# Two masked slots of attention become VectorE products; layer norm's chain moves to slot 10

## The chip, the cores and the metric

One NeuronCore of a Trainium2 chip runs the whole program. The metric is the device time of one execution in microseconds (us). Its engines work side by side and meet at semaphores: TensorE (PE; its weight loads are listed apart as PEld), VectorE (DVE), ScalarE (ACT), GpSimd (POOL), and the queues that issue DMAs (SPq for SyncE's).

## The reference

A graph attention layer with an additive log-adjacency, then a top-2 mixture of experts, both on a layer norm and with a residual:

```python
x: [16, 512, 128]   adj: [16, 512, 512]   8 heads of 16, 8 experts, hidden size 341
q, k, v  = heads of layernorm(x) @ Wq.T, Wk.T, Wv.T
scores   = q @ k.T / 4 + log(adj + 1e-06)
attn     = softmax(scores)
x        = x + (attn @ v) @ Wo.T + bo
y        = layernorm(x)
top2     = top_k(softmax(y @ router.T), 2)          # gates: the two, normalised
x        = x + sum over the two experts e of gate_e * (silu(y @ w1_e.T) * (y @ w3_e.T)) @ w2_e.T
```

Since exp(s + log(a + 1e-6)) is exp(s) * (a + 1e-6), the adjacency can enter in two ways: as a mask added to the scores in PSUM before the exponential, or as a product with the exponentials behind it.

## The kernel before

Four stages follow each other: projections of all 16 graphs (to about 80 us), attention with output projection, second layer norm and routing (to about 710 us), the experts over 72 blocks of 256 rows, and the sum of both choices. The change touches attention alone.

Attention runs one **window** per graph b, `body(b, ...)`, on every engine; each engine has the same windows, and semaphores join them. A window has 16 **slots** s. A slot handles one pair of heads against one tile of 128 keys: g = s // 8 is the group of four heads, s % 8 // 2 is the key tile (0 to 3), s % 2 the pair. In a slot, in this order:

- PE (function `tensor`) computes the scores of two heads (L1058, two matmuls into the two banks `ST`), then, for the next graph, raw scores for its row maxima (L1072, two matmuls into `SM`, two buffers). In even slots it then adds the values product (L1018) of the two slots that lie four back, so `values(6)` stands in slot 10 and needs the finished weights of slots 6 and 7. Odd slots carry small work: router L1087 in slot 1, a turn of the maxima L1027 in 3 and 11, turns L1032 in 5 and 13, L1105 in 7, the output projection L1111 in 9, ranks L1120 in 11, the turn of the normed rows L1148 in 15.
- ACT (`scalar`) takes two exponentials (L796), one for each head, and then what its list has for the slot. It works through its list in order. PE may overwrite a bank of `ST` only when the exponential of that bank in the slot before is done.
- The weights of a slot then need the adjacency. In `POOL_SLOTS` (2, 3, 6, 7, 10, 11, 14, 15; key tiles 1 and 3) GpSimd multiplies (L690), in `DVE_SLOTS` (5, 13) VectorE does (L967), and in the six **masked slots** (0, 1, 4, 8, 9, 12) PE adds the log of the adjacency to the scores ahead of them (L1052, four matmuls: two heads, high and low part of the mask).
- DVE (`vector`) takes the row maxima of `SM` (L960, the reduce) in each slot; PE's slot s needs the reduce of slot s - 2. Between the reduces stand its small steps, in an order written out by hand: logits in slot 1 (`shift_logits`, on which ACT's router exponential in slot 2 waits), choices in 3 to 6, `low_part` in 3 and 10, `normalise` in 4 and 12, `split_log` in 6 (L842, the low part of the mask), residual and norm statistics in 9 and 10, `norm_shift` in 12.
- POOL (`gpsimd`) has its eight products, eight scatters of rows of graph b - 3 to memory by expert (L700, indirect DMAs, slots 0, 1, 4, 4, 5, 5, 8, 9), and once a window adds 1e-6 to key tiles 1 and 3 (L714). It too works in order.

The mask of the next graph is built on ACT in slots 4 and 5 (`log_mask`, L770 and L773) over key tiles 0 and 2. The second layer norm of graph b - 1 runs as statistics (DVE, 9 and 10), the inverse root (ACT `invert`, slots 11 and 12), `norm_shift` (DVE, 12), and `norm` (ACT, four passes L756 in slot 13, which waits for `norm_shift`). Graphs 4 to 13 run in a hardware loop of two windows.

## Time and profile before

| | us |
|---|---|
| median of 3 runs | 1067.48 |
| lowest and highest | 1062.83, 1068.44 |
| the profiled execution | 1064.56 |
| its span, first to last instruction | 1062.8 |
| TensorE's mean granted clock in it | 0.923 |
| busy: PE, DVE, ACT, POOL | 892.1, 808.3, 561.7, 680.7 |

The table's busy times are sums over the whole span. They don't tell which engine sets the end in attention, since there every engine waits for another at some point of each window; for that one window has to be read on each engine's timeline.

### The profile page before, as it was taken

To read this page: it belongs to the slowest core of one execution; us is meant where nothing else is said; L and a number is where in the kernel's file an instruction comes from. 1 tells how busy PE (TensorE), PEld (TensorE's weight loads), DVE (VectorE), ACT (ScalarE), POOL (GpSimd) and SP (SyncE) were. 2 spreads that over 40 slices of the span, in tenths; PEclk is the share of its full clock that TensorE was granted. 3 is DMA by queue.
4 is the path that set the end of the run, shared out by engine and by line. 5 is a ranking of instruction groups with operands and counts; after the bars stand their busy time and mean duration, and the time that the engine had idled before them with its cause. 6 is when DMAs were issued, how large, how long until landed. Compare 5 with 4: busy or idle time off the path is not lost. (4 is left out here: it accounts for less than half of the span.)

```text
span 1062.8 us, 21786 instructions
## 1 busy us (share of the span) xinstructions
PE 892.1 (84%) x5634; PEld 556.6 (52%) x5634; DVE 808.3 (76%) x1791; ACT 561.7 (53%) x1181; POOL 680.7 (64%) x479
## 2 busy tenths in 40 slices
PE   5866999999989988999899989618999999999800
PEld 3542334444444443444344434218999999999800
DVE  7968768888778778777887783247888988998746
ACT  6541646777666667675767676403333333333334
POOL 4540656687788788877887888652555555555534
PEclk9995879999999999999999999758999999999955
DMA  5985122134223331323132210036777777777367
GB/s 180 331 278 183 64 77 94 52 101 111 86 61 105 90 100 55 113 88 95 60 114 85 71 61 19 25 118 197 217 215 215 223 216 213 218 221 218 124 223 255
DMA packets 76740, 148.13 MB, mean 139 GB/s; under 512 B 17312, under 2 KB 38560, under 8 KB 74656
## 3 DMA queue, kind: packets, MB, share of 16 engines
q1 hardware_dynamic: 68000, 129.73, 40.9%
q0 software_dynamic: 8704, 17.97, 4.8%
q8 instruction: 16, 0.26, 0.1%
q14 instruction: 20, 0.16, 0.1%
HBM read 106.99 MB, written 40.13 MB: 138 GB/s over the span
## 5 line engine op out<-in xcount | busy, mean ns | idle before, releaser
L690 POOL TENSOR_TENSOR weights<-weights,adj_T 128x1024 f32<-128x1024 f32 x128 | 306.2, 2415 | 124.6 <-ACT weights L796 123.3
L796 ACT ACTIVATE weights<-psum 128x512 f32<-128x512 f32 x512 | 277.7, 595 | 185.4 <-PE psum L1058 183.9
L960 DVE TENSOR_REDUCE minus_max<-psum 128x2 f32<-128x1024 f32 x256 | 307.9, 1218 | 78.4 <-PE psum L1072 76.9
L1239 POOL DMA_INDIRECT outs_by_choice<-block_out,row_of_result x144 | 158.7, 1102 | 141.7 <-issue 61.0
L1058 PE MATMUL psum<-q_stack,k_stack 50*128 50x512 f32 x512 | 163.3, 515 | 21.3 <-ACT weights L796 19.7
L1355 PE MATMUL psum<-block_T_parts,w_parts 128*128 128x256 f32 x1296 | 175.8, 290 | 4.1 <-DVE block_T_parts L1266 2.9
L1355 PEld LDWEIGHTS psum<-block_T_parts,w_parts 128*128 128x128 f32 x1296 | 160.7, 192 | 13.4 <-DVE block_T_parts L1266 8.1
L700 POOL DMA_INDIRECT rows_by_expert<-xn,row_index x128 | 136.8, 1069 | 34.5 <-issue 31.6
L1018 PE MATMUL psum<-weights,v_pad 128*32 128x512 f32 x1024 | 141.8, 627 | 16.1 <-POOL weights L690 16.0
L1058 PEld LDWEIGHTS psum<-q_stack,k_stack 50*128 50x128 f32 x512 | 63.3, 189 | 169.6 <-ACT weights L796 114.1
L1072 PE MATMUL psum<-k_stack,q_stack 48*128 48x512 f32 x512 | 130.8, 442 | 11.7 <-DVE minus_max L960 8.8
L1052 PE MATMUL psum<-log_adj_T,four_ident 128*128 128x512 f32 x384 | 124.2, 448 | 6.4 <-ACT weights L796 5.4
L1383 ACT COPY block_T<-psum 128x256 f32<-128x256 f32 x72 | 26.8, 372 | 181.5 <-PE psum L1344 174.8
L1368 PE MATMUL psum<-weights 128*128 128x128 f32 x864 | 108.4, 275 | 0.6 <-DVE weights L1296 0.6
L1368 PEld LDWEIGHTS psum<-weights 128*128 128x128 f32 x864 | 102.1, 192 | 0.8 <-DVE weights L1296 0.7
L1052 PEld LDWEIGHTS psum<-log_adj_T,four_ident 128*128 128x128 f32 x384 | 67.3, 202 | 55.8 <-ACT weights L796 44.5
L1296 DVE TENSOR_TENSOR weights<-weights,psum 128x768 f32<-128x768 f32 x72 | 68.7, 954 | 3.1 <-ACT weights L1391 2.6
L1072 PEld LDWEIGHTS psum<-k_stack,q_stack 48*128 48x128 f32 x512 | 56.8, 199 | 18.8 <-DVE minus_max L960 12.9
L1391 ACT ACTIVATE weights<-psum 128x768 f32<-128x768 f32 x72 | 58.7, 816 | 2.0 <-PE psum L1355 2.0
L1018 PEld LDWEIGHTS psum<-weights,v_pad 128*32 128x32 f32 x1024 | 20.5, 110 | 65.1 <-issue 38.5
L1470 DVE SCALAR_TENSOR_TENSOR results_of_choices<-results_of_choices,gates 128x128 f32<-128x128 f32 x64 | 28.1, 500 | 24.2 <-ACT results_of_choices L1460 24.1
L1344 PE MATMUL psum<-ident,block_rows 128*128 128x128 f32 x144 | 28.0, 277 | 20.1 <-DMA block_rows<-rows_by_expert 20.1
(143 smaller groups left out, 1062.9 us busy)
## 6 DMA issues: line engine op xcount, KB each, us to landing
qk_parts_dram<-weights SPq DMA_DIRECT2D x16, 1024.0 KB, 5.0
adj_T<-adjT SPq DMA_DIRECT2D x16, 1024.0 KB, 5.1
w_block<-w SPq DMA_DIRECT2D x36, 384.0 KB, 3.2
weights<-w SPq DMA_DIRECT2D x72, 192.0 KB, 2.6
weights<-w SPq DMA_DIRECT2D x36, 384.0 KB, 3.4
q_stack<-qk_parts_dram SPq DMA_DIRECT2D x192, 64.0 KB, 2.2
k_stack<-qk_parts_dram SPq DMA_DIRECT2D x192, 64.0 KB, 2.2
block_rows<-rows_by_expert SPq DMA_DIRECT2D x72, 130.0 KB, 3.0
```

Source lines behind the costliest of these rows:

```text
L690: pool.tensor_tensor(ex[:, s % RING, :, :], ex[:, s % RING, :, :], adj[:, u, s % HALF // 2, :].unsqueeze(1).to_broadcast([P, 2, NODES]), A ...
L700: pool.indirect_dma_start(rows_d[:, :], bass.IndirectOffsetOnAxis(ap=pos2[:, cu, t, k:k + 1], axis=0), xn[:, cu, t, :], None).then_inc(sca ...
L796: act.activation(ex[:, s % RING, h, :], ST[h], ACT.Exp, scale=DH ** -0.5).then_inc(exp_ready, 1)
L960: dve.tensor_reduce(mx[:, 2 * (1 - u) + g, col:col + HALF + 1:HALF], SM[s % 2], AX.X, ALU.max, negate=True).then_inc(max_done, 1)
L1018: last = pe.matmul(OT[32 * head:32 * head + 32, :], vp[:, vu, t, g * GROUP + head, :], ex[:, (s + j // 2) % RING, j % 2, :], start=(t == 0 ...
L1052: pe.matmul(ST[h], ident4[:, :], mask[:, u, part, kt // 2, :], start=(part == 0), stop=False)
L1058: pe.matmul(ST[h], ks[row:row + ROWS + SHIFTS, buf, pair, kt * P:(kt + 1) * P], qs[row:row + ROWS + SHIFTS, buf, pair, :], start=not maske ...
L1072: last = pe.matmul(SM[s % 2][:, h, :], qs[row:row + ROWS, buf, pair, qt * P:(qt + 1) * P], ks[row:row + ROWS, buf, pair, :], start=True, s ...
L1239: pool.indirect_dma_start(outs_d[:, :], bass.IndirectOffsetOnAxis(ap=dest[:, q, t:t + 1], axis=0), yr[:, q, t, :], None).then_inc(y_out[q] ...
L1296: dve.tensor_tensor(hid[:, q % 2, :, :], act1[:, q % 2, :, :], H[q % 2][:, :, BLOCK:2 * BLOCK], ALU.mult).then_inc(hid_ready, 1)
L1355: last = pe.matmul(H[q % 2][:, t, a * BLOCK:(a + 1) * BLOCK], w13_parts[:, q % 2, w, c:c + P], xT_parts[:, q % 2, x, :], start=(i == 0), s ...
L1368: last = pe.matmul(Y[:, t2 * P:(t2 + 1) * P], hid[:, (q - 1) % 2, t, t2 * P:(t2 + 1) * P], w2[:, (q - 1) % DEEP, t, :], start=(t == 0), st ...
```

## The change

- `DVE_SLOTS` becomes (0, 1, 8, 9): four products on VectorE (key tile 0) in the place of two. By `PRODUCT_AT` they stand at (slot, half) (1, 0), (1, 1), (10, 0) and (10, 1) of DVE's list, each behind the reduce of that slot.
- The masked slots that are left are 4, 5, 12 and 13, all on key tile 2, so the mask holds one tile; ACT's two logarithms and DVE's `split_log` handle 512 columns instead of 1024.
- POOL adds 1e-6 in slot 1 of the graph's own window, behind the second scatter and ahead of its first product, no longer in slot 5 of the window before.
- ACT's two `invert` steps both stand in slot 10, DVE's `norm_shift` at (10, 1), and ACT's `norm` is cut into halves in slots 12 and 13. PE's wait ahead of L1148 counts both halves.

```diff
-DVE_SLOTS = (5, 13)
+DVE_SLOTS = (0, 1, 8, 9)
+PRODUCT_AT = {(1, 0): 0, (1, 1): 1, (10, 0): 8, (10, 1): 9}
+MASK_TILE = 2
...
-                if maxima and s == 5:
-                    wait_alone(pool, m, adj_loaded[v], 16 * nv + 16)
-                    pool.tensor_scalar(adj[:, v, 1::2, :], adj[:, v, 1::2, :], ADJ_EPS, 1.0,
+                if scores and s == 1:
+                    wait_alone(pool, m, adj_loaded[u], 16 * n + 16)
+                    pool.tensor_scalar(adj[:, u, 1::2, :], adj[:, u, 1::2, :], ADJ_EPS, 1.0,
                                        ALU.add, ALU.mult).then_inc(adj_ready, 1)
...
-                act.activation(mask[:, u, 0, :, :], adj[:, u, 0::2, :], ACT.Ln, bias=eps[:, 0:1])
+                act.activation(mask[:, u, 0, :], adj[:, u, MASK_TILE, :], ACT.Ln, bias=eps[:, 0:1])
...
-                if s == 13 and tail:
-                    norm(b - 1, n - (1 - u), 1 - u)
+                if s in (12, 13) and tail:
+                    norm(b - 1, n - (1 - u), 1 - u, s - 12)
...
-                if s in (11, 12) and tail:
-                    invert(b - 1, s - 11)
+                if s == 10 and tail:
+                    invert(b - 1, 0)
+                    invert(b - 1, 1)
...
-                    if half == 1 and scores and s in DVE_SLOTS:
-                        if s == DVE_SLOTS[0]:
+                    if scores and (s, half) in PRODUCT_AT:
+                        at = PRODUCT_AT[s, half]
+                        if at == DVE_SLOTS[0]:
                             wait_alone(dve, m, adj_loaded[u], 16 * n + 16)
-                        wait_alone(dve, m, exp_ready, EXPS * b + 2 * s + 2)
+                        wait_alone(dve, m, exp_ready, EXPS * b + 2 * at + 2)
...
+                    if tail and (s, half) == (10, 1):
+                        norm_shift(b - 1)
...
-                elif s in MASK_SLOTS:
-                    pe.wait_ge(exp_ready, EXPS * vb + 2 * s + 2)
+                elif s in DVE_SLOTS:
                     pe.wait_ge(made_dve, N_DVE * vb + DVE_SLOTS.index(s + 1) + 1)
```

VectorE at the start of a window, before (slots 0 to 3; L960 is the reduce, L898 and L902 are `shift_logits`, L910 and L913 the first choice):

```order
L960 TENSOR_REDUCE minus_max<-psum 128x2 x2
L898 TENSOR_REDUCE minus_max_logit<-psum 128x4
L902 TENSOR_TENSOR router_probs<-psum,minus_max_logit 128x32
L960 TENSOR_REDUCE minus_max<-psum 128x2 x2
L910 TENSOR_REDUCE prob_sum<-router_probs 128x4
L913 MAX top_probs<-router_probs 128x8 x4
L850 TENSOR_TENSOR minus_max_parts<-psum,minus_max_parts 16x128
```

The same place of the changed kernel, whose line numbers are three higher (L971 is the product):

```order
L963 TENSOR_REDUCE minus_max<-psum 128x2 x2
L971 SCALAR_TENSOR_TENSOR weights<-adj_T,weights 128x1024
L901 TENSOR_REDUCE minus_max_logit<-psum 128x4
L971 SCALAR_TENSOR_TENSOR weights<-adj_T,weights 128x1024
L905 TENSOR_TENSOR router_probs<-psum,minus_max_logit 128x32
L963 TENSOR_REDUCE minus_max<-psum 128x2 x2
L913 TENSOR_REDUCE prob_sum<-router_probs 128x4
```

Two products now stand ahead of the second step of `shift_logits`.

VectorE in slots 9 to 11, before (L872 is the residual, L879 and L884 the statistics, L850 `low_part`, L941 and L947 `pick_rows`):

```order
L872 TENSOR_TENSOR x_all<-psum,x_all 128x512
L879 BN_STATS ln_stats<-x_all 128x6 x4
L960 TENSOR_REDUCE minus_max<-psum 128x2
L884 BN_AGGR ln_mean_var<-ln_stats 128x2 x4
L850 TENSOR_TENSOR minus_max_parts<-psum,minus_max_parts 16x128
L960 TENSOR_REDUCE minus_max<-psum 128x2
```

And in the changed kernel (L892 is `norm_shift`, L853 `low_part`):

```order
L875 TENSOR_TENSOR x_all<-psum,x_all 128x512
L882 BN_STATS ln_stats<-x_all 128x6 x4
L963 TENSOR_REDUCE minus_max<-psum 128x2
L971 SCALAR_TENSOR_TENSOR weights<-adj_T,weights 128x1024
L887 BN_AGGR ln_mean_var<-ln_stats 128x2 x4
L971 SCALAR_TENSOR_TENSOR weights<-adj_T,weights 128x1024
L892 SCALAR_TENSOR_TENSOR ln_minus_mean_rstd<-ln_mean_var,ln_rstd 128x4
L853 TENSOR_TENSOR minus_max_parts<-psum,minus_max_parts 16x128
L963 TENSOR_REDUCE minus_max<-psum 128x2
```

Both products and `norm_shift` have come in between the reduces of slots 10 and 11, one product ahead of the variance that ACT waits for.

ScalarE from slot 9 on in the changed kernel (L798 are the exponentials, L736 and L740 `invert`, L758 the halves of `norm`):

```order
L798 ACTIVATE weights<-psum 128x512 x4
L736 ACTIVATE ln_log_var<-ln_mean_var,ln_eps 128x4
L740 ACTIVATE ln_rstd<-ln_log_var 128x4
L798 ACTIVATE weights<-psum 128x512 x2
L730 CAST minus_max_parts<-psum 16x128
L726 COPY values_T<-psum 128x512
L798 ACTIVATE weights<-psum 128x512 x2
L758 ACTIVATE xn<-x_all,ln_minus_mean_rstd,ln_rstd 128x128 x2
```

The inverse root now stands ahead of the exponentials of slot 11, where it stood behind them.

GpSimd over one window, before (L700 scatters, L690 products, L714 the added 1e-6):

```order
L700 DMA rows_by_expert<-xn,row_index 67840x130 x2
L690 TENSOR_TENSOR weights<-weights,adj_T 128x1024 x2
L700 DMA rows_by_expert<-xn,row_index 67840x130 x4
L714 TENSOR_SCALAR adj_T<-adj_T 128x2x512
L690 TENSOR_TENSOR weights<-weights,adj_T 128x1024 x2
```

And in the changed kernel:

```order
L702 DMA rows_by_expert<-xn,row_index 67840x130 x2
L715 TENSOR_SCALAR adj_T<-adj_T 128x2x512
L692 TENSOR_TENSOR weights<-weights,adj_T 128x1024 x2
L702 DMA rows_by_expert<-xn,row_index 67840x130 x4
L692 TENSOR_TENSOR weights<-weights,adj_T 128x1024 x2
```

The added 1e-6 has moved from behind the products of slots 2 and 3 to ahead of them.

## Rows read from the trace of the kernel before

**Rows 1.** Stretches: length, busy PE, PEld, DVE, ACT, POOL, clock, DMA, GB/s.

```profile
367.00:403.00 36.00, 33.00 (x199) 14.72 (x201) 29.05 (x56) 25.09 (x54) 29.77 (x18) 1.00 0.31 90
```

**Rows 2.** PE's timeline (start, length, what, idle before): ends of four windows.

```profile
243.01 0.66 PE L1148 MATMUL psum<-ident,xn 128*128 128x128 f32 x4
...
388.25 0.66 PE L1148 MATMUL psum<-ident,xn 128*128 128x128 f32 x4
...
423.41 0.66 PE L1148 MATMUL psum<-ident,xn 128*128 128x128 f32 x4
...
638.86 0.66 PE L1148 MATMUL psum<-ident,xn 128*128 128x128 f32 x4
```

**Rows 3.** PE's timeline: slots 15, 8, 9 and the values product of slot 10.

```profile
350.42 0.98 PE L1058 MATMUL psum<-q_stack,k_stack 50*128 50x512 f32 x2 [1.18 <-ACT weights L796]
...
369.82 1.18 PE L1052 MATMUL psum<-log_adj_T,four_ident 128*128 128x512 f32 x4
370.93 0.51 PE L1058 MATMUL psum<-q_stack,k_stack 50*128 50x512 f32 x2
...
371.61 1.06 PE L1018 MATMUL psum<-weights,v_pad 128*32 128x512 f32 x8
372.60 1.20 PE L1052 MATMUL psum<-log_adj_T,four_ident 128*128 128x512 f32 x4
...
377.53 1.06 PE L1018 MATMUL psum<-weights,v_pad 128*32 128x512 f32 x8 [1.31 <-POOL weights L690]
```

**Rows 4.** POOL's timeline of one window.

```profile
350.92 4.69 POOL L690 TENSOR_TENSOR weights<-weights,adj_T 128x1024 f32<-128x1024 f32 x2 [2.94 <-ACT weights L796]
355.77 1.01 POOL L700 DMA_INDIRECT rows_by_expert<-xn,row_index  x1
...
360.76 4.72 POOL L690 TENSOR_TENSOR weights<-weights,adj_T 128x1024 f32<-128x1024 f32 x2 [2.72 <-ACT weights L796]
...
368.21 1.82 POOL L700 DMA_INDIRECT rows_by_expert<-xn,row_index  x1 [0.30 <-issue]
...
371.36 1.33 POOL L714 TENSOR_SCALAR adj_T<-adj_T 128x1024 f32<-128x1024 f32 x1
372.77 4.71 POOL L690 TENSOR_TENSOR weights<-weights,adj_T 128x1024 f32<-128x1024 f32 x2
```

**Rows 5.** DVE's timeline of one window.

```profile
349.40 1.21 DVE L967 SCALAR_TENSOR_TENSOR weights<-adj_T,weights 128x1024 f32<-128x1024 f32 x1
350.54 2.36 DVE L960 TENSOR_REDUCE minus_max<-psum 128x2 f32<-128x1024 f32 x2
354.72 1.23 DVE L960 TENSOR_REDUCE minus_max<-psum 128x2 f32<-128x1024 f32 x1 [1.83 <-PE psum L1072]
358.17 1.23 DVE L960 TENSOR_REDUCE minus_max<-psum 128x2 f32<-128x1024 f32 x1 [2.22 <-PE psum L1072]
...
370.56 1.21 DVE L842 TENSOR_TENSOR log_adj_T<-log_adj_whole,log_adj_T 128x1024 fp32r<-128x1024 f32 x1
```

**Rows 6.** ACT's timeline: norm in slot 13, what follows, and the first logarithm.

```profile
348.24 1.65 ACT L756 ACTIVATE xn<-x_all,ln_minus_mean_rstd,ln_rstd 128x128 f32 x4 [0.78 <-DVE ln_minus_mean_rstd L889]
349.79 2.25 ACT L796 ACTIVATE weights<-psum 128x512 f32<-128x512 f32 x4
...
364.55 1.15 ACT L770 ACTIVATE log_adj_T<-adj_T,adj_eps 128x1024 fp32r<-128x1024 f32 x1
```

**Rows 7.** Timelines of POOL and of DVE in the window of graph 0.

```profile
118.07 5.72 POOL L690 TENSOR_TENSOR weights<-weights,adj_T 128x1024 f32<-128x1024 f32 x2 [3.34 <-ACT weights L796]
```

```profile
118.54 3.00 DVE L842 TENSOR_TENSOR log_adj_T<-log_adj_whole,log_adj_T 128x1024 fp32r<-128x1024 f32 x1
```

**Rows 8.** Two stretches, PE alone: busy (instructions), clock, DMA, GB/s.

```profile
354.00:356.00 2.00, 2.00 (x12) 0.50 0.48 137
62.00:64.00 2.00, 0.00 (x0) 1.00 0.28 102
```

**Rows 9.** PE's timeline: mask matmuls at the start of graph 1.

```profile
140.56 2.08 PE L1052 MATMUL psum<-log_adj_T,four_ident 128*128 128x512 f32 x4
```

32 lines of the change are left out of this document (15 added, 17 removed).

## The prediction

> **What bounds the kernel now.** I read the stage's busy sums first, then one window on each engine's timeline, and last the waits that end on PE, since PE's order ties the others together. In a stretch of about one window PE is busy 33.0 of 36 us, POOL 29.8, DVE 29.1, ACT 25.1 [rows 1]. The time that counts is the period of a window: eleven windows from 243.01 to 638.86 take 395.85 us, 35.99 us each, and an undisturbed one takes 423.41 - 388.25 = 35.16 us [rows 2]. The neighbours of such a window are about 1.5 us longer, because PE runs a few us of them at the lower of its two clocks (0.50, which is 1.2 GHz, at 354 to 356 us) [rows 8].
>
> PE waits at two places of a window worth naming [rows 3]: 1.18 us in slot 15 for an exponential, and 1.31 us in slot 10 for POOL's products of slots 6 and 7. The first comes from layer norm: ACT waits 0.78 us for DVE's shift, then spends 1.65 us on norm, while the scores of slot 14 lie ready [rows 6]. The second says that POOL is as late as PE. POOL's row of work shows it: after its products of slots 14 and 15 and two scatters it waits 2.72 us for the exponential of slot 2, and from then on it never waits until the products of slot 7 end at 377.48 [rows 4]. So of PE's work, what lies between slots 0 and 2 and between slots 10 and 14 sets the period; what lies between slots 3 and 10 does not, for POOL's unbroken row runs beside it.
>
> **The change, part by part.** A mask group takes 370.93 - 369.82 = 1.11 us of PE; scores and maxima of a slot 371.61 - 370.93 = 0.68, a values product 372.60 - 371.61 = 0.99 [rows 3]. Six groups become four: 2.22 us less PE work in a window. But by place: the groups of slots 0 and 1 (2.22 us) leave the part that counts, those of 8 and 9 (2.22) the part that POOL covers; slot 5 gets one there at no cost, slot 13 one (1.11 us) in the part that counts.
>
> POOL then sets the period, and its loop is the sum. From the end of slot 14's exponentials: two products 4.7, two scatters 2.4 (each 1.0 with gaps of 0.15 to 0.3), the moved addition 1.33 + 0.1, two products 4.7, four scatters 4.9, two products 4.7 [rows 4], together 22.8 us. In before the four scatters took 5.8, since one of them, beside DVE's product of slot 5, took 1.82 instead of 0.96. DVE's products of slots 0 and 1 now fall on the first two scatters, so I put 0.9 of it back: 23.7. Taking the addition out of slot 5 is thus worth nothing: it moves into time in which POOL waited, but that waiting ends anyway, and the loop keeps it.
>
> On this term the Trainium skill speaks otherwise ("SBUF — State Buffer", "Who interferes with whom"): a VectorE instruction with two SBUF inputs takes only the read side of the port pair that it shares with GpSimd, while the descriptors of a GpSimd DMA need the write side, so a scatter should not be slowed. The row of 1.82 us beside a product says that it is. By the page the term would be 0 and the time about 11 us lower than mine.
>
> The rest of the loop runs from the end of the products of slot 7 to the end of slot 14's exponentials; it took 350.92 + 36.8 - 377.48 = 10.2 us before (36.8 is the longer of two neighbouring periods, 2 x 35.99 - 35.16). Now DVE's product of slot 8 stands between the reduce of slot 10 and the variance. DVE's row up to there is long (below), and POOL's product of slot 7 is still running when it comes. What then happens a row of graph 0 shows: a DVE instruction with two SBUF operands that begins 0.47 us into a POOL product takes 3.00 instead of 1.21, so it starts when POOL's product ends, and POOL's next waits for it (5.72 instead of 4.7) [rows 7]. So: product 1.14 (the pitch, 350.54 - 349.40 [rows 5]), variance 0.3 (estimate), both inversions 0.5 (estimate, two tiny ACT steps), one exponential 0.55 (four take 2.25 [rows 6]), semaphores 0.1: PE's slot 12 starts 2.6 us after POOL's product. Then slot 12 with mask and values 2.8, slot 13 with mask and turn 2.4, slot 14's scores and exponentials behind half of norm (0.8) 2.2: 10.0 us. One mask group more is paid for by the layer norm chain: its 0.78 us of wait and half of its 1.65 us leave slot 13. The second DVE product and `norm_shift` lie beside PE's slot 12 and cost nothing; ACT's first half of norm must also wait for the scatters of slots 8 and 9 to land, which I expect just in time (0 to 0.4 us, in the range).
>
> A second loop comes to nearly the same. DVE waited 1.83 and 2.22 us for PE at the reduces of slots 0 and 1 [rows 5]; two products of 1.14 eat most of this, with up to 0.4 us for POOL's product of slot 15. They stand ahead of `shift_logits`, so ACT's router exponential, and behind it the exponentials of slot 3, come some 1.4 us later than PE could use them, and PE stalls in slot 4. Counted from slot 0's scores by the pitches above: `shift_logits` ends at 6.7, slot 4 begins at 7.6, and PE's turn in slot 5, for which DVE's `normalise` waits, ends at 12.8. From there DVE has no pause: six reduces of 1.14, the split (0.6 instead of 1.21 [rows 5]), the product 1.14, and about 3.0 of small steps (an estimate from their few tenths each), 11.6 together. It has the variance 24.4 us into the window, against 24.6 by POOL's products. That is why removing POOL's work alone would not help. Its total rises from about 28 us by 2.28 less 0.6 to 29.7.
>
> ACT's two logarithms halve (1.15 to about 0.6 each [rows 6]); ACT is not late there, so 0.
>
> Period: 23.7 + 10.0 = 33.7, and 33.9 with the small waits above. I add 0.8 for stretches at the lower clock, the mean of before (35.99 - 35.16): 34.7. The gain is 1.3 us in each of the 12 windows of graphs 3 to 14: 15.5 us. Outside them POOL has no scatters or no maxima are taken. Before graph 0: split halved, 0.6. Graph 0 starts at the low clock, where a mask group takes 2.0 (seen at graph 1 [rows 9]): two groups less, less what DVE needs, 2.5. Graph 1 starts at the low clock behind a DVE stall that may go: 1.5 (between 0 and 4). Graph 2 is at DVE's loop: 0. Graph 15: one mask more behind POOL: -0.5. Sum: 19.6 us. Against the profiled execution's 1064.56 that is 1045; the median lies 2.9 above it, so I give 1048.
>
> **Rivals.** (1) All of PE's saving shows: 2.22 of masks and the 1.18 of slot 15 leave each window. It needs POOL's loop to be shorter than my 33.9, say with no slowed scatter and exponentials of slot 11 on time. Against it: POOL's rows sum to 22.8 before any wait. 12 x 3.4 + 4.1 outside = 45 less: 1022; half way, 1035.
>
> (2) The clock. My period has PE idle for about 3 us in slot 10, where it was 1.31. After a stall of 1.18 us before, PE ran low about every second window. If it now runs low for some 3 us in slots 11 to 13 of every window, that part counts in full: 1.7 instead of 0.8, and with a second such stretch 2.5. Gain 0.4 or -0.4 a window: 1059 to 1068. Against it: in the projections PE is idle for 2 us and more and keeps the full clock [rows 8].
>
> (3) Slower: the shared port turns. If DVE reaches slot 8's product while POOL is in the product of slot 6, not 7 (2.2 us earlier by my table), it takes the turn between them: POOL's product of slot 7, and so PE's slot 10, comes 1.14 us later, and the product of slot 9 does the same to the next. Two turns on POOL's loop are 2.3 us, a period of 37.0: 12 x 1.0 longer, less 4.1 outside: 1075, more if the clock falls too. For it: DVE's and POOL's loops are within 1 us of each other. The Trainium skill (same page and section) has the pair as an exclusive lock held for a whole instruction; rows 7 agree.
>
> That the masks don't leave PE can't be: the order of the instructions shows it.
>
> **How the numbers follow.** My forecast 0.50 (1038 to 1060), (1) 0.12, (2) 0.20, (3) 0.18. A change under 0.5% (5.3 us) can't be told from none. Faster: 0.48 + 0.12 + 0.08 = 0.68; same: 0.02 + 0.12 + 0.02 = 0.16; slower 0.16. The range leaves out half of (1) and half of (3) and ends at 1034 and 1076.
>
> **What would show it.** Right: POOL's products of slots 2 and 3 follow the addition with no wait for ACT; PE waits 2.5 to 3 us for POOL in slot 10 and nothing in slot 15; PE stalls about 1 us before slot 4; L971 at slot 8 lasts longer than 1.21; the period is 33.9 between clock dips. Wrong: POOL waits for exponentials in slots 2 or 6 (PE or DVE sets the pace), or POOL's pairs take 5.8 instead of 4.7 (rival 3), or the clock is below 1 at slots 11 to 13 (rival 2).

## The result, and the profile after

The changed kernel takes 1083.24 us (median of 4 runs, 1078.48 to 1085.67) against 1067.96 (4 runs, 1062.83 to 1072.17) of the kernel before: a ratio of 1.014, 95% interval 1.008 to 1.020. It is slower by 15 us, where 1048 was forecast with a range up to 1076. The profiled execution took 1085.29 us, its span 1083.5; that of before took 1064.56. So 20.7 us are to be found between the two traces. Where a run below has two medians, the one in brackets is that of its fast executions alone, as are all ratios; an execution more than 1.5% above the fastest of its kernel counts as slow.

Lines of the page of the kernel after: the busy times, PE's clock in 40 equal slices of the span, and the group of DVE's products (busy us, mean ns | idle before, releaser):

```profile
PE 883.5 (82%) x5506; PEld 547.1 (50%) x5506; DVE 866.6 (80%) x1823; ACT 548.2 (51%) x1181; POOL 680.3 (63%) x479
...
PEclk9995598788888999999999999657999999999955
...
L971 DVE SCALAR_TENSOR_TENSOR weights<-adj_T,weights 128x1024 f32<-128x1024 f32 x64 | 91.7, 1436 | 1.0 <-ACT weights L798 1.0
```

And the clock of the kernel before:

```profile
PEclk9995879999999999999999999758999999999955
```

Both dip early (slices 4 to 6 of the kernel before, 4 and 5 of the kernel after; 9 stands for 90% or more of full speed). The kernel after is at 7 or 8 tenths in slices 7 to 13 (162 to 352 us) as well, and at 9 from there almost to the end of the stage: this points to the windows up to graph 5. A product of DVE lasts 1436 ns on average where an undisturbed one lasts 1.21 us, so some of them are held up.

**Where the time goes, window by window.** PE's timeline, ends of windows of the kernel after (graphs 1, 2, 4, 5, 6, 14 and 15), as in [rows 2]:

```profile
180.05 0.66 PE L1151 MATMUL psum<-ident,xn 128*128 128x128 f32 x4
...
227.10 0.66 PE L1151 MATMUL psum<-ident,xn 128*128 128x128 f32 x4
...
305.67 0.66 PE L1151 MATMUL psum<-ident,xn 128*128 128x128 f32 x4
...
347.61 0.66 PE L1151 MATMUL psum<-ident,xn 128*128 128x128 f32 x4
...
381.48 0.66 PE L1151 MATMUL psum<-ident,xn 128*128 128x128 f32 x4
...
653.87 0.66 PE L1151 MATMUL psum<-ident,xn 128*128 128x128 f32 x4
...
690.50 0.66 PE L1151 MATMUL psum<-ident,xn 128*128 128x128 f32 x4
```

The nine windows of graphs 6 to 14 take 653.87 - 347.61 = 306.3 us, 34.03 each; before they took 36.0 each, so 17.7 us are gained, 6 us more than the 11.7 forecast for them (1.3 each). All of it and more is lost elsewhere, by the same rows of both traces: 5.7 us up to the end of graph 1 (180.05 against 174.4), 13.5 in graph 2 (47.0 against 33.5), 0.4 in graph 3, 7.4 in graph 4 (43.1 against 35.7), 5.7 in graph 5 (41.9 against 36.2), 2.0 in graph 15 and some 3.6 behind the last window.

**A window that went as forecast.** POOL, PE and ACT in the window 347.61 to 381.48 of the kernel after (timeline: start, length, what, idle before and releaser), which answers to [rows 3, 4]:

```profile
346.97 4.71 POOL L692 TENSOR_TENSOR weights<-weights,adj_T 128x1024 f32<-128x1024 f32 x2 [5.96 <-ACT weights L798]
...
353.14 1.03 POOL L702 DMA_INDIRECT rows_by_expert<-xn,row_index  x1 [0.30 <-issue]
353.37 1.21 DVE L971 SCALAR_TENSOR_TENSOR weights<-adj_T,weights 128x1024 f32<-128x1024 f32 x1
354.24 1.24 POOL L715 TENSOR_SCALAR adj_T<-adj_T 128x1024 f32<-128x1024 f32 x1
355.66 4.73 POOL L692 TENSOR_TENSOR weights<-weights,adj_T 128x1024 f32<-128x1024 f32 x2 [0.18 <-POOL adj_T L715]
...
370.41 1.07 PE L1021 MATMUL psum<-weights,v_pad 128*32 128x512 f32 x8 [1.83 <-POOL weights L692]
370.86 1.22 DVE L971 SCALAR_TENSOR_TENSOR weights<-adj_T,weights 128x1024 f32<-128x1024 f32 x1
372.40 0.30 ACT L736 ACTIVATE ln_log_var<-ln_mean_var,ln_eps 128x4 f32<-128x4 f32 x1 [2.93 <-DVE ln_mean_var L887]
373.39 2.35 DVE L892 SCALAR_TENSOR_TENSOR ln_minus_mean_rstd<-ln_mean_var,ln_rstd 128x4 f32<-128x4 f32 x1
373.47 1.22 PE L1055 MATMUL psum<-log_adj_T,four_ident 128*128 128x512 f32 x4 [0.95 <-ACT weights L798]
380.84 2.37 POOL L692 TENSOR_TENSOR weights<-weights,adj_T 128x1024 f32<-128x1024 f32 x1 [2.78 <-ACT weights L798]
```

POOL's row runs unbroken from 346.97 to the end of slot 7's products at 370.35, 23.4 us where 23.7 were reckoned; the tail to 380.84 is 10.5 where 10.0 were. PE waits 1.83 us for POOL in slot 10 (2.5 to 3 were expected) and no longer in slot 15. Over the whole window PE's clock is full (stretch, length, busy PE, clock, DMA, GB/s):

```profile
346.00:382.00 36.00, 32.30 (x200) 1.00 0.32 89
```

**A long window.** The window of graph 4 (262.6 to 305.7) of the kernel after, timeline of SP's queue, ACT, PE, DVE and POOL:

```profile
265.77 3.73 SPq L178 DMA_DIRECT2D k_stack<-qk_parts_dram  x6
...
269.98 0.35 SPq L643 DMA_DIRECT2D adj_T<-adjT  x1
...
276.16 0.72 ACT L772 ACTIVATE log_adj_T<-adj_T,adj_eps 128x512 fp32r<-128x512 f32 x1 [2.90 <-DMA adj_T<-adjT]
...
277.42 0.98 PE L1061 MATMUL psum<-q_stack,k_stack 50*128 50x512 f32 x2 [1.66 <-ACT weights L798]
...
280.13 5.52 DVE L845 TENSOR_TENSOR log_adj_T<-log_adj_whole,log_adj_T 128x512 fp32r<-128x512 f32 x1
...
280.40 4.69 POOL L692 TENSOR_TENSOR weights<-weights,adj_T 128x1024 f32<-128x1024 f32 x2
...
286.84 0.52 PE L1075 MATMUL psum<-k_stack,q_stack 48*128 48x512 f32 x2 [3.45 <-DVE minus_max L963]
...
292.31 2.42 DVE L971 SCALAR_TENSOR_TENSOR weights<-adj_T,weights 128x1024 f32<-128x1024 f32 x1
```

ACT's first logarithm waits 2.90 us for the adjacency, whose transfer stands behind the two stacks in SP's queue. The exponentials behind it come late, PE stands 1.66 us, DVE arrives at the split (L845) late. The split has two operands in SBUF; 0.27 us after its start POOL begins a pair of products, and the split lasts 5.52 us instead of 0.68, through both of them. The maxima behind it are late, PE stands 3.45 us, and then runs at the lower clock (0.50 in both stretches below, the first of which is in graph 2):

```profile
192.00:198.00 6.00, 6.00 (x21) 0.50 0.02 4
288.00:294.00 6.00, 6.00 (x30) 0.50 0.04 12
```

In this trace the wait of 1.66 us is followed by matmuls at the full clock, the wait of 3.45 us by matmuls at the lower one. At the end of the window DVE's product of slot 8 is held by a POOL product (2.42), the variance comes late, and PE waits again 2.11 us. Graph 5 has the same rows (the adjacency 2.61 us late, the split 5.81). In the kernel before ACT never waited more than 0.31 us for the adjacency of a graph after the first; in the changed kernel it waits 0.59 to 1.62 us for it in the windows of graphs 6 to 14 too.

**Graph 2**, timeline of the kernel after:

```profile
186.12 2.41 POOL L692 TENSOR_TENSOR weights<-weights,adj_T 128x1024 f32<-128x1024 f32 x1 [0.86 <-ACT weights L798]
186.35 3.26 DVE L971 SCALAR_TENSOR_TENSOR weights<-adj_T,weights 128x1024 f32<-128x1024 f32 x1
...
189.98 0.27 PE L1030 MATMUL psum<-ident,minus_max 128*16 128x128 f32 x1 [3.22 <-DVE router_probs L905]
...
212.53 2.60 DVE L971 SCALAR_TENSOR_TENSOR weights<-adj_T,weights 128x1024 f32<-128x1024 f32 x1
...
215.46 0.30 ACT L736 ACTIVATE ln_log_var<-ln_mean_var,ln_eps 128x4 f32<-128x4 f32 x1 [3.83 <-DVE ln_mean_var L887]
216.53 2.07 PE L1055 MATMUL psum<-log_adj_T,four_ident 128*128 128x512 f32 x4 [3.02 <-ACT weights L798]
```

No scatters lie on POOL here, so its products fall beside DVE's. The product of slot 1 is held until POOL's is done; behind it stand the router's logits, and PE waits 3.22 us for them. In slot 10 the same happens with the product of slot 8: behind it stands the variance, for which ACT waits 3.83 us with all exponentials behind it, and PE 3.02.

### The profile page after: what moved, and what is told of

The parts are those of the page before. It is cut to its first block and busy times, and to the rows that moved or that the text cites. A ratio compares the mean times of both kernels' runs of the same rounds, so it can differ in the third digit from the quotient of the medians.

```text
span 1083.5 us, 21587 instructions
## 1 busy us (share of the span) xinstructions
PE 883.5 (82%) x5506; PEld 547.1 (50%) x5506; DVE 866.6 (80%) x1823; ACT 548.2 (51%) x1181; POOL 680.3 (63%) x479
## 3 DMA queue, kind: packets, MB, share of 16 engines
q1 hardware_dynamic: 68000, 129.73, 41.3%
## 5 line engine op out<-in xcount | busy, mean ns | idle before, releaser
L692 POOL TENSOR_TENSOR weights<-weights,adj_T 128x1024 f32<-128x1024 f32 x128 | 309.4, 2437 | 141.1 <-ACT weights L798 138.5
L798 ACT ACTIVATE weights<-psum 128x512 f32<-128x512 f32 x512 | 277.5, 596 | 139.2 <-PE psum L1061 138.8
L963 DVE TENSOR_REDUCE minus_max<-psum 128x2 f32<-128x1024 f32 x256 | 304.3, 1215 | 25.0 <-PE psum L1075 24.8
L1061 PE MATMUL psum<-q_stack,k_stack 50*128 50x512 f32 x512 | 166.3, 531 | 7.2 <-ACT weights L798 6.0
L1021 PE MATMUL psum<-weights,v_pad 128*32 128x512 f32 x1024 | 151.3, 666 | 20.5 <-POOL weights L692 20.5
L1358 PEld LDWEIGHTS psum<-block_T_parts,w_parts 128*128 128x128 f32 x1296 | 161.0, 193 | 13.5 <-DVE block_T_parts L1269 8.1
L1055 PE MATMUL psum<-log_adj_T,four_ident 128*128 128x512 f32 x256 | 87.2, 468 | 26.7 <-ACT weights L798 26.7
L971 DVE SCALAR_TENSOR_TENSOR weights<-adj_T,weights 128x1024 f32<-128x1024 f32 x64 | 91.7, 1436 | 1.0 <-ACT weights L798 1.0
L1055 PEld LDWEIGHTS psum<-log_adj_T,four_ident 128*128 128x128 f32 x256 | 47.5, 214 | 75.3 <-ACT weights L798 59.8
L1075 PEld LDWEIGHTS psum<-k_stack,q_stack 48*128 48x128 f32 x512 | 57.6, 206 | 29.2 <-DVE minus_max L963 23.7
L862 DVE RECIPROCAL row_sum_inverse<-psum 128x16 f32<-128x16 f32 x32 | 8.2, 257 | 58.4 <-PE psum L1035 52.0
```

Source lines behind the costliest of these rows:

```text
L692: pool.tensor_tensor(ex[:, s % RING, :, :], ex[:, s % RING, :, :], adj[:, u, s % HALF // 2, :].unsqueeze(1).to_broadcast([P, 2, NODES]), A ...
L798: act.activation(ex[:, s % RING, h, :], ST[h], ACT.Exp, scale=DH ** -0.5).then_inc(exp_ready, 1)
L963: dve.tensor_reduce(mx[:, 2 * (1 - u) + g, col:col + HALF + 1:HALF], SM[s % 2], AX.X, ALU.max, negate=True).then_inc(max_done, 1)
L971: dve.scalar_tensor_tensor(ex[:, at % RING, :, :], adj[:, u, at % HALF // 2, :].unsqueeze(1).to_broadcast([P, 2, NODES]), ADJ_EPS, ex[:, a ...
L1021: last = pe.matmul(OT[32 * head:32 * head + 32, :], vp[:, vu, t, g * GROUP + head, :], ex[:, (s + j // 2) % RING, j % 2, :], start=(t == 0 ...
L1055: pe.matmul(ST[h], ident4[:, :], mask[:, u, part, :], start=(part == 0), stop=False)
```

## The experiments

The theory at the start (A): the loss comes from DVE instructions with two SBUF operands that POOL's products hold, the split of graphs 4 and 5 above all. Its rival (B): what counts is who waits, whatever the form: ACT for the adjacency and the variance, PE for the router. For orientation, the windows of the profiled executions, the two with norm's chain apart left out (us, from the starts of PE's transposes as above). Each row is one execution, and executions of one kernel differ by up to 26 us (adjacency early: 1065.94 to 1091.61), so another execution of the same kernel need not have the same windows.

```
                          end g1   g2    g3    g4    g5   g6-14 mean  g15
before                    174.4   33.5  35.1  35.7  36.2    36.0     34.6
after                     180.1   47.0  35.5  43.1  41.9    34.0     36.6
split late                179.6   42.1  33.8  36.4  35.9    34.0     35.1
adjacency early           180.3   47.0  35.6  36.3  35.4    35.1     36.6
logits first              180.4   38.4  33.5  40.9  40.9    34.5     36.9
split with one operand    176.4   40.4  33.9  43.4  41.3    34.3     36.2
split late, logits first  176.7   36.3  40.5  41.3  40.5    34.5     34.4
 and adjacency early      178.4   40.1  35.2  35.9  33.9    34.2     34.4
variance first            179.0   39.8  34.2  38.3  41.2    34.2     35.2
all four                  181.9   43.3  33.8  34.0  35.6    34.0     35.2
split late, adj. early    180.2   40.5  33.9  33.9  34.4    34.1     35.0
addition back             179.2   37.6  33.9  40.6  35.6    36.0     35.3
```

### The split behind slot 12

```diff
-                    if maxima and (s, half) == (6, 1):
-                        split_log(b + 1, 1 - u)
...
                     if scores and s == 12:
                         normalise(b, 0, half)
+                    if maxima and (s, half) == (12, 1):
+                        split_log(b + 1, 1 - u)
```

> The changed kernel with one edit: DVE's split of the mask stands at (12, 1), behind normalise, no longer at (6, 1) where POOL begins its products of slots 6 and 7. Theory (port turns): the windows of graphs 4 and 5, where the split lasted 5.5 and 5.8 us instead of 0.68, fall from 43 to about 34 us, 17 us less; the splits of graphs 0 to 2 (2.1, 1.95, 1.4) give back some 3 more: 1083 - 20 = 1063. Rival (clock): PE's idle time in slot 10 alone makes it run at 1.2 GHz, the blocked split is only beside it: within 5 us of the changed kernel, 1078 to 1084. Rival (norm's chain holds ACT in slot 10): no change either.

Measured: 1066.35 us (1065.32), ratio to the kernel before 1.0008 [0.9972, 1.0043]. All 16 splits last 0.67 or 0.68; graphs 4 and 5 take 36.4 and 35.9. This looked like A. But ACT's wait for the adjacency in graph 4 had also fallen, from 2.90 to 2.02 us, so the run doesn't separate the two.

### The adjacency between the stacks of q and k

```diff
-                    load_group(b + 1, nv, v, 1)
+                    wait_alone(sp, m, qk_loaded[2 * v + 1], QK_DMAS * nv)
+                    load_stacks(sp, m, qk_d, b + 1, v, 1, slice(0, 1))
...
                     load_adj(b + 1, v)
+                    load_stacks(sp, m, qk_d, b + 1, v, 1, slice(1, 2))
```

> The changed kernel with one edit: SP issues the adjacency of the next graph between the six q and the six k transfers, about 2.9 us earlier. Theory: ACT's wait for it in slot 4 (2.9 and 2.6 us in the long windows of graphs 4 and 5, 0.9 in the short ones) is what makes DVE late enough for POOL's products to get the port first, so both windows become short: 17 us less, about 1066; ACT's wait is gone everywhere. Rival: the split would be blocked anyway since POOL's row sets the moment; then 0 to 4 us less.

Measured: 1080.03 us (1074.76), ratio 1.0088 [1.0044, 1.0132], an interval that overlaps the changed kernel's. In the profiled execution (1082.39 us, one of the longer ones of this run) ACT waits for no adjacency after the first graph's, the splits of graphs 4 and 5 last 0.68, and these windows take 36.3 and 35.4. The chain of the long window is cut at its first link. Most of the 13 us won there is lost again in this execution in graphs 6 to 14, whose mean rises from 34.0 to 35.1 with windows of 35.5 to 37.3 among them, and graph 2 stays at 47.0.

### The products without the chain of norm, and the chain without the products

The first is made in the changed kernel:

```diff
-                if s in (12, 13) and tail:
-                    norm(b - 1, n - (1 - u), 1 - u, s - 12)
+                if s == 13 and tail:
+                    norm(b - 1, n - (1 - u), 1 - u)
...
-                if s == 10 and tail:
-                    invert(b - 1, 0)
-                    invert(b - 1, 1)
+                if s in (11, 12) and tail:
+                    invert(b - 1, s - 11)
...
-                    if tail and (s, half) == (10, 1):
-                        norm_shift(b - 1)
...
+                    if tail and s == 12 and half == 0:
+                        norm_shift(b - 1)
```

> The changed kernel with layer norm's chain as before: inversions in slots 11 and 12, shift at 12, norm whole in slot 13. Theory: the chain is not what costs the 15 us. ACT's waits of 2.9 us for the variance in slot 10 go, the wait and the 1.65 us of norm in slot 13 come back, so the short windows grow by 0.5 to 1.2 us (33.9 to about 34.8): 1083 + 8 = 1091 if the long windows stay. Rival (the chain causes the loss): 1065 or less.

Measured: 1115.73 us (1115.60), ratio 1.0468 [1.0416, 1.052]. The direction was right, the size not: with the chain at its old place the windows of graphs 5 to 13 take 37.5 us each, 3.5 more than in the changed kernel. PE runs at the low clock from the values product of slot 10 to the mask of slot 12, norm comes as one block in slot 13, and POOL waits 5.13 us for slot 14 instead of 2.78:

```profile
403.68 1.93 PE L1019 MATMUL psum<-weights,v_pad 128*32 128x512 f32 x8 [2.80 <-POOL weights L692]
...
416.81 4.70 POOL L692 TENSOR_TENSOR weights<-weights,adj_T 128x1024 f32<-128x1024 f32 x2 [5.13 <-ACT weights L797]
```

The other half is the reverse of this diff, made in the kernel before.

> The kernel before with the third part of the change alone: the shift of norm, the inversions and the normalisation in slots 10 to 13 as the change has them; six masked slots and GpSimd's loop stay. Nothing is left out. Theory (the window of the kernel before is set half by GpSimd's loop and half by the tail from its last product over the normalisation to PE's transposes; in the changed kernel the chain's old place costs 32 us): an earlier chain can only shorten the tail where PE's slot 12 waits for the normalisation, and PE, with its six masks, has about 35 us of work in a window, so 1050 to 1066. Rival: the chain in slot 10 waits there for GpSimd's last scatter and holds the maxima and exponentials behind it, which the kernel before has no room for: 1075 to 1100.

Measured: 1109.5 us, ratio 1.0413 [1.0374, 1.0451], and the mechanism was in neither the theory nor the rival. From graph 3 to 14 the windows take 38.7 to 40.1 us. Timeline of one:

```profile
396.74 5.21 DVE L891 SCALAR_TENSOR_TENSOR ln_minus_mean_rstd<-ln_mean_var,ln_rstd 128x4 f32<-128x4 f32 x1 [0.60 <-ACT ln_rstd L739]
397.21 4.71 POOL L690 TENSOR_TENSOR weights<-weights,adj_T 128x1024 f32<-128x1024 f32 x2
...
403.34 0.79 PE L1074 MATMUL psum<-k_stack,q_stack 48*128 48x512 f32 x2 [2.77 <-DVE minus_max L962]
...
406.98 1.21 DVE L969 SCALAR_TENSOR_TENSOR weights<-adj_T,weights 128x1024 f32<-128x1024 f32 x1
407.10 5.67 POOL L690 TENSOR_TENSOR weights<-weights,adj_T 128x1024 f32<-128x1024 f32 x2 [5.17 <-ACT weights L797]
...
436.10 4.70 POOL L690 TENSOR_TENSOR weights<-weights,adj_T 128x1024 f32<-128x1024 f32 x2
436.44 4.39 DVE L891 SCALAR_TENSOR_TENSOR ln_minus_mean_rstd<-ln_mean_var,ln_rstd 128x4 f32<-128x4 f32 x1 [0.60 <-ACT ln_rstd L739]
```

The shift, four elements in a row with two SBUF operands, begins 0.47 us ahead of POOL's pair for slots 10 and 11 and is held through both products. Behind it on DVE stand the maxima, for which PE waits. In the changed kernel the shift begins 0.47 us into the pair and is held for one product (2.35 us), which nobody waits for.

The moment of the start doesn't decide between one product and two. All twelve shifts of graphs 3 to 14 of this run are held to the end of the pair (4.28 to 5.34 us), and four of them begin 0.11 to 0.45 us inside it, as the one at 436.44. And DVE's product at 406.98 begins 0.12 us ahead of a pair and isn't held at all: it takes 1.21, and POOL's pair 5.67. What the traces show side by side is this. A pair that holds a DVE instruction through both of its products follows a scatter without a gap, and no DVE product is running as it begins; so it was with the twelve shifts and the splits of graphs 4 and 5. The pair of 407.10 comes after POOL had waited 5.17 us. In the changed kernel the pair follows a scatter too, but DVE's second product (372.28 to 373.47) is still running as it begins, and the pair takes 5.14 instead of 4.7. That this is what decides was not tried in a run.

Each half alone costs over 40 us against the kernel before, and the two together 15: their prices don't add.

### The router's logits ahead of slot 1's products

```diff
+                    if route and s == 1:
+                        shift_logits(b - 2, half)
                     if scores and (s, half) in PRODUCT_AT:
...
-                    if route and s == 1:
-                        shift_logits(b - 2, half)
```

> The changed kernel with shift_logits ahead of the product in both halves of slot 1. Theory: the router step is ready about 1.1 us earlier, the exponentials of slot 3 with it, PE's stall of 0.65 + 0.29 us ahead of slot 4 goes, in the first windows (no scatters, DVE's second product lasts 3.3 us beside POOL's) more than that: the long window of graph 2 (47 us) loses some us. The short windows are held by POOL's row and stay at 33.9. So 3 to 10 us less, 1075 to 1080. Rival (DVE's row sets the period everywhere): 1.1 us in each of 15 windows, 16 us less.

Measured: 1076.22 us (1075.42), ratio 1.0059 [1.0017, 1.0101]. Graph 2 falls from 47.0 to 38.4 us, so the router behind the held product goes with 8.6 us of its loss; the last experiment takes the hold itself away and finds 9.4. Graphs 4 and 5 take 40.9 each although their splits last 0.68: a first sign against A.

### The split with one operand

```diff
-            dve.tensor_tensor(mask[:, u, 1, :], whole[:, :],
-                              mask[:, u, 0, :].bitcast(F32), ALU.subtract
+            dve.tensor_reduce(mask[:, u, 1, :], whole[:, :].unsqueeze(2), AX.X, ALU.max
```

> The changed kernel with one operation altered in its form alone: the split of the logarithms, VectorE's subtraction with two operands in SBUF, becomes an operation on the same 128 x 512 elements at the same place in the order, which reads one operand. The low part of the logarithm is then the whole logarithm, so that part of the third key tile's mask isn't what the reference wants; nothing else is left out. Theory A (a VectorE operation with two SBUF operands that begins just before GpSimd's pair of products is held until both are done): the operation of graphs 4 and 5 takes 0.7 to 1.4 us instead of 5.5 and 5.8, although it starts as late as before; the windows that took 43.1 and 41.9 us take 34 to 36, and the time is 1064 to 1070, as with the split in slot 12 (1066.35). Theory B (what costs the time is that VectorE comes late to the split and has too much in this stretch, or that PE waits for the mask of the adjacency's logarithm, whatever the split's operands are): the windows of graphs 4 and 5 stay at 41 to 43 us and the time within 4 us of the changed kernel's, 1079 to 1087.

Measured: 1069.29 us, ratio 1.0039 [1.0011, 1.0067]. The time is theory A's, but by the wrong windows. Graphs 4 and 5 still take 43.4 and 41.3, as B said; what became shorter are the first windows (graph 1 ends 3.7 us earlier, graph 2 is 6.6 shorter), where splits of 1.4 to 2.1 us had been held. Graph 4 of this run:

```profile
264.25 0.72 ACT L772 ACTIVATE log_adj_T<-adj_T,adj_eps 128x512 fp32r<-128x512 f32 x1 [2.90 <-DMA adj_T<-adjT]
...
265.50 1.28 PE L1060 MATMUL psum<-q_stack,k_stack 50*128 50x512 f32 x2 [1.67 <-ACT weights L798]
...
268.48 4.88 POOL L692 TENSOR_TENSOR weights<-weights,adj_T 128x1024 f32<-128x1024 f32 x2
268.71 0.68 DVE L845 TENSOR_REDUCE log_adj_T<-log_adj_whole 128x512 fp32r<-128x512 f32 x1
...
282.23 0.30 ACT L736 ACTIVATE ln_log_var<-ln_mean_var,ln_eps 128x4 f32<-128x4 f32 x1 [3.84 <-DVE ln_mean_var L886]
...
283.31 2.07 PE L1054 MATMUL psum<-log_adj_T,four_ident 128*128 128x512 f32 x4 [3.76 <-ACT weights L798]
```

The operation with one operand begins 0.23 us into a pair that follows a scatter and runs at full speed beside it, where a shift with two operands that began 0.28 us into such a pair took 4.45 us (the run with norm's chain alone). So the hold goes with the form that reads two operands, not with the place in the order. But the adjacency is late all the same, PE stands, runs at the low clock (0.50 from 266 to 275 us), and the window is lost at its other end: ACT stands 3.84 us for the variance behind a held product of slot 8.

### Moves together

The split late and the logits first; then the adjacency early as well.

> The changed kernel with two moves: the split of the logarithms in slot 12 instead of slot 6, and in slot 1 the shift of the router's logits ahead of VectorE's products instead of behind them. Nothing is left out. If the two losses are apart in the program (the split in the windows of graphs 4 and 5, the products that hold up the router in graphs 1 and 2), they add: the split's move alone gave 16.9 us, the other alone 7.0 against the changed kernel, of which the window of graph 2 gave 8.6; both give 1058 to 1062. Rival: each move mended the same thing, a late VectorE at the start of a window, by a shifted phase; then both together give no more than the better one, 1064 to 1069.

> As the run with the split in slot 12 and the logits first, and in addition the adjacency's transfer issued between the stack of q and the stack of k instead of behind both. Nothing is left out. Theory: with the split out of slot 6 the wait for the adjacency (2.6 to 2.9 us on ScalarE in graphs 4 and 5) has no VectorE operation behind it that meets GpSimd's products, so its removal is worth at most the 1.4 to 1.7 us that PE stood there twice: 0 to 3 us less than the run without it. Rival: the stack of k lands later, and PE waits for it at the raw scores of slots 8 to 11; then 2 to 10 us more than the run without it.

Measured: 1072.92 us (1071.66), ratio 1.0037 [0.9998, 1.0075], and 1059.34, ratio 0.9946 [0.9924, 0.9967]. The first is worse than either expectation: with the split out of the way, ACT waits 3.54 and 3.48 us for the adjacency in graphs 4 and 5, and both windows take over 40 us. The second differs from it by the transfer's place alone, and is 12.3 us faster (1059.34 against 1071.66); 0 to 3 had been expected. With the split of one operand this is the evidence for B: the long windows of graphs 4 and 5 go with the adjacency's landing, not with the split alone. Over the profiled executions of the changed kernel and these variants, graph 4's window was 40.9 to 43.4 us where ACT waited 2.6 us or more for it, and 33.9 to 38.3 where it waited 0 to 2.0. Two runs lie between: norm's chain moved back (a wait of 2.35 us, a window of 42.9) and the addition moved back, below (2.15 and 40.6). So a late adjacency brings the long window about; that it isn't the only way is seen in graph 5 of the next run.

### The variance ahead of slot 8's product

```diff
+                    if tail and (s, half) in STATS_AT:
+                        norm_stats(b - 1, STATS_AT.index((s, half)))
                     if scores and (s, half) in PRODUCT_AT:
...
-                    if tail and (s, half) in STATS_AT:
-                        norm_stats(b - 1, STATS_AT.index((s, half)))
```

> The changed kernel with one swap on VectorE in slot 10: the aggregation of mean and variance (0.36 us) ahead of the product of slot 8 (1.2 to 2.6 us) instead of behind it. Nothing is left out. Theory (the logarithm of the variance, now in ScalarE's slot 10 ahead of the exponentials, waits there for VectorE; where the product is held up by one of GpSimd's, in the windows of graphs 2, 4 and 5, ScalarE stands 3.8 us, PE 2.1 to 3.8 us ahead of slot 12, and PE's clock then falls to half): PE waits there 0 to 1.5 us, each of these windows is 2 to 5 us shorter, the windows of 33.9 us, which GpSimd's loop sets, stay, and the time is 1068 to 1077. Rival (the long windows come from the wait for the adjacency and the split alone, which are earlier in the window): 1081 to 1085.

Measured: 1064.4 us, ratio 0.9968 [0.9939, 0.9997]. One group of instructions of 0.36 us moved ahead of one product wins 19 us, more than expected. In graph 2 PE's wait ahead of slot 12 falls from 3.02 to 1.95 us, and the clock behind it stays full (1.22 us for the mask matmuls that took 2.07):

```profile
209.54 1.22 PE L1055 MATMUL psum<-log_adj_T,four_ident 128*128 128x512 f32 x4 [1.95 <-ACT weights L798]
```

Graph 2 is 7.2 us shorter, graph 4 4.8, graph 5 only 0.7. In graph 4 DVE's two products of slots 8 and 9 are now themselves held (4.51 us together), and graph 5 stays at 41.2 with no wait for the adjacency at all, which was not expected.

> The changed kernel with four moves: the split in slot 12, the adjacency's transfer between the stacks of q and k, the router's logits ahead of slot 1's products, and mean and variance ahead of slot 8's product. Nothing is left out. With the first three 1059.34 us were measured, and in the profile of it the windows of graphs 2 to 4 still take 40.1, 35.2 and 35.9 us, with waits of ScalarE for the variance of 3.0 to 3.8 us and half the clock behind them, the others 33.9. Theory: 1053 to 1057, the windows of graphs 2 to 4 two to five us shorter. Rival (the wait for the variance is hidden wherever GpSimd sets the window, and in graph 2 another wait takes its place): 1058 to 1061.

Measured: 1063.25 us, ratio 0.9955 [0.9924, 0.9986]: the variance's move gives nothing on top of the other three. Graph 4 fell to 34.0, but graph 2 rose to 43.3: there the products of slots 8 and 9 took 5.3 us together beside POOL's, and PE waited 2.38 us for them.

### The best version

> The changed kernel with two moves: the split in slot 12 (alone 1066.35 us) and the adjacency's transfer between the stacks of q and k (alone 1080.03 us). Nothing is left out. With the router's logits moved as well these gave 1059.34. Theory (the adjacency's late landing is what starts the long windows where the split doesn't lengthen them, as in the run with the split and the logits moved, 1072.92 us with four windows of 40 to 41 us): the two moves without the third give 1059 to 1063. Rival (it takes the logits' move too, because VectorE comes late to slot 1's products): 1064 to 1068, as the split's move alone.

Measured: 1056.56 us (1050.6 to 1059.4), ratio 0.9896 [0.986, 0.9931], 2 us below the theory's range. Split late and adjacency early, without the logits' move, beat both kernels, the one before by 1.0%. From graph 3 to 14 every window but one (35.9) takes 33.8 to 34.4 us. Its first windows keep their loss (graph 2: 40.5).

### POOL's addition back in slot 5

```diff
-                if scores and s == 1:
-                    wait_alone(pool, m, adj_loaded[u], 16 * n + 16)
-                    pool.tensor_scalar(adj[:, u, 1::2, :], adj[:, u, 1::2, :], ADJ_EPS, 1.0,
+                if maxima and s == 5:
+                    wait_alone(pool, m, adj_loaded[1 - u], 16 * (n + u) + 16)
+                    pool.tensor_scalar(adj[:, 1 - u, 1::2, :], adj[:, 1 - u, 1::2, :], ADJ_EPS, 1.0,
```

> The changed kernel with GpSimd's addition of the small number to the adjacency (1.24 us) back in slot 5 of the window before, where the kernel before has it, instead of in slot 1 of its own window. Nothing is left out. Theory (the addition takes GpSimd the same time at either place and lies in the loop at both; in slot 5 it waits for the adjacency, which lands 2.6 to 2.9 us late in the windows of graphs 4 and 5, but in slot 1 it stands right ahead of a pair of products on which PE waits): within 5 us of the changed kernel, 1078 to 1088, and the windows of graphs 6 to 14 stay at 33.9 to 34.4. Rival (the addition's new place shifts GpSimd's pairs onto VectorE's split in graphs 4 and 5): those two windows shrink to 35 or 36 us and the time is 1066 to 1071.

Measured: 1075.86 us, ratio 1.0084 [1.0047, 1.0121]. Neither the theory nor the rival fits. The time is 2 us below the theory's range, but as the sum of two large shifts: the windows up to graph 5 are 20 us shorter, those of graphs 6 to 14 take 36.0 instead of 34.0. In these, PE falls to the low clock in slot 12 of some windows (2.07 us for the mask matmuls):

```profile
458.75 2.07 PE L1055 MATMUL psum<-log_adj_T,four_ident 128*128 128x512 f32 x4 [1.00 <-ACT weights L798]
```

In this execution the steady windows are thus about 2 us longer with the addition at its old place. In POOL's own sum it cancels, as the prediction had it; what differs in the rows is PE's clock.

In graph 2 it is the other way round, 37.6 us instead of 47.0. In slot 1 the addition runs beside DVE's first product, which takes 1.77 us (at 184.57) instead of 1.22; so DVE's second one begins 0.23 us behind POOL's product instead of ahead of it, is held (3.26 us), and PE waits 3.22 for the router. Without the addition there the same DVE product and the same wait are:

```profile
184.93 1.22 DVE L971 SCALAR_TENSOR_TENSOR weights<-adj_T,weights 128x1024 f32<-128x1024 f32 x1
...
186.51 0.27 PE L1030 MATMUL psum<-ident,minus_max 128*16 128x128 f32 x1 [0.61 <-DVE router_probs L905]
```

So in these two executions the addition's new place gives about 18 us in the settled windows and takes about as much in the early ones, a price that neither the prediction nor the expectation had.

## Why the prediction was wrong

**Where the forecast and the trace part.** The forecast for the profiled execution was 1045, it took 1085.3, and the 40.3 us between them are: the windows to graph 2, 23.8 (4.6 of gain forecast, 19.2 of loss measured); graphs 3 to 5, 17.4 (3.9 of gain, 13.5 of loss); graphs 6 to 14, 6.0 the other way; graph 15, 1.5; what follows the last window, 3.6.

**The window's period: right where it held.** 33.9 us was reckoned, 33.8 to 34.4 came in each window of graphs 6 to 14, with POOL as the engine that sets it. Two terms were off in opposite ways. The 0.9 for a scatter beside DVE's product did not come with the products of slots 0 and 1: they begin after the scatter (353.37 against 353.14) and leave it at 1.03. Only the last of four took 1.24, behind a split that began 0.28 us before it. The tail was 10.5 instead of 10.0. So the sum met the period to a tenth partly by luck, one error covering the other. The reading of the Trainium skill that stood against this term ("SBUF — State Buffer", "Who interferes with whom": scatters aren't slowed) was right for a scatter that starts first. It was wrong for one that starts behind DVE, as in the run with three moves:

```profile
413.80 1.30 DVE L975 SCALAR_TENSOR_TENSOR weights<-adj_T,weights 128x1024 f32<-128x1024 f32 x1
...
414.17 1.81 POOL L704 DMA_INDIRECT rows_by_expert<-xn,row_index  x1 [0.17 <-issue]
```

**The step that failed first: "I add 0.8 for stretches at the lower clock ... The gain is 1.3 us in each of the 12 windows of graphs 3 to 14".** One undisturbed window was worked out and multiplied by twelve. Nine of the twelve were even better than that (2.0 us each, since the low clock was all but gone); graph 3 gave nothing, and graphs 4 and 5 lost 13.1 us. The trace of before could not show their loss, but it had the links: the adjacency's transfer behind the stacks, and the split in slot 6 just ahead of POOL's pair.

**The step behind it: "ACT is not late there, so 0".** ACT's logarithm became the place where graphs 4 and 5 broke: it waited 2.90 and 2.61 us for the adjacency. Removing that wait alone, or with the split late, brought both windows to 36.3 us or less. Halving the logarithms was priced, the landing of their operand was not. The split, taken as 0.6 us that only shrinks, was likewise priced without what may hold it: 5.52 and 5.81 us.

**"Outside them": forecast as 4.1 us of gain, measured as a loss, the largest miss of all.** The windows to graph 2 lost 19.2 us where 4.6 of gain was put down (0.6, 2.5, 1.5, 0). With [rows 7] at hand, a DVE instruction of 1.21 us held to 3.00 in graph 0, four more such instructions in windows where POOL has no scatters were booked as a gain, with a deduction for "what DVE needs" whose size the prediction doesn't derive. A single product there lasted up to 3.26 us, two behind each other up to 4.67. Graph 15 cost 2.0, not 0.5.

**"The second DVE product and `norm_shift` lie beside PE's slot 12 and cost nothing".** True in the steady windows: the shift lasts 2.35 us there and the period is the same as in the runs where it lasts 0.15. But the same shift, held through both products of POOL's pair, is what the windows of 39 us show in the kernel before with norm's chain moved. What is free depends on what DVE and POOL are doing as the pair begins, and not only on the place in the order.

**The rivals.** Rival 3 had the right sign and the right mechanism, a hold between DVE and POOL, at the wrong place: it was laid on POOL's loop in the steady windows (a period of 37.0), and there the product of slot 8 came after POOL's slot 7 and lasted 1.22. The holds lay in the first windows and in graphs 4 and 5, and what they cost was not POOL's time but what stands behind them on DVE: maxima, logits, variance. Rival 2, the clock, was absent where it was placed and present in the long windows. Rival 1 was not seen. Of the list of signs, these were right: the moved addition followed by its pair without a wait for ACT, no wait in slot 15, the period; a stall ahead of slot 4 was there with 0.63 us instead of 1. Wrong: PE's wait in slot 10 (1.83) and a lengthened product at slot 8.

**What stays open.** Whether each variant's windows are those of most of its executions isn't known, since one was profiled. What decides between a hold through one product and through two was not tried. No variant brought graph 2 below 36.3 us, against 33.5 before, nor the end of graph 1 below 176.4 against 174.4. The moves of the logits, the split and the variance shift this loss between places and don't add. Why graphs 4 and 5 in particular have the adjacency late by 2.6 us and more, and none after them by more than 1.62, was not tried; in the traces SP's issues for the stack of k took 3.73 and 4.05 us there instead of about 2.75. Which of the rows of the run with norm's chain back makes its windows 3.5 us longer was not tried either. Nor was the held shift of the norm chain alone tested by its form, as the split was; that it makes that kernel's windows long is read from the trace.

## What to carry to other kernels

Before moving work to VectorE beside a GpSimd that multiplies, look at what stands behind the moved instruction in VectorE's order and who waits for it: the instruction can be held for one or two whole GpSimd products, and the price is the late maxima, statistics or logits, not the instruction itself. Put the small results that others wait for ahead of the large products. A period worked out for a settled window should not be multiplied over the windows in which the pipeline fills or a transfer lands late: name the wait that is tightest there and price its slip.

## What the hardware showed that was not expected

- A VectorE instruction with two SBUF operands can be held through both of a back-to-back pair of GpSimd products: 5.52 and 5.81 us for work of 0.68, and 4.28 to 5.34 for a shift of 4 elements a row (0.15 where nothing holds it). In these cases the pair followed a scatter without a gap and no VectorE product was running as it began, whether the instruction began ahead of the pair (by up to 0.60 us) or inside it (by up to 0.45). Beside a pair that came after a wait of GpSimd, a VectorE product that began 0.12 us ahead took 1.21 and the pair 5.67. With a VectorE product running as the pair began, a shift was held through one (2.35). The same 128x512 work with one operand ran in 0.68 beside a pair.
- A scatter of GpSimd goes by who is first: 1.03 us where the VectorE product starts 0.23 us after it, 1.81 where the product starts 0.37 us before it.
- Two parts of the change that cost about 50 and 43 us alone cost 15 together.
